# A mixture-of-experts and spectral-attention layer on one core: gathers released in pairs in the expert loop, and a longer, rarer GpSimd memset between the gathers of the tail

## The chip, the cores and the metric

The kernel runs on one core of a Trainium2 chip. The metric is the time of one execution in microseconds on the device. TensorE does the matrix multiplications, VectorE and ScalarE the elementwise work, and GpSimd (called POOL in the rows) issues the indirect DMAs, which gather rows of a table in HBM by a list of row numbers.

## What is computed

The input is 4 batches of 512 tokens with 256 features. It is normalised, and the output is the sum of the input, an attention branch and a feed-forward branch:

```
xn = layernorm(x)
# attention branch: per head of 16, unit spectra of q and kv, kv summed over time
q, kv  = xn @ W_q.T, xn @ W_kv.T          # 16 heads of 16
qf, kf = fft(q)/|fft(q)|, cumsum(fft(kv)/|fft(kv)|, time)
attn   = ifft(qf * kf).real @ W_o.T
# feed-forward branch: 2 shared experts, and the 6 best of 32 routed experts a token
gates  = top-6 of softmax(xn @ router_w + router_b), renormalised
ffn    = mean_shared(expert(xn)) + sum_e gates[:, e] * expert_e(xn)
expert = relu(xn @ w1 + b1) @ w2 + b2     # 256 -> 176 -> 256
out    = x + attn + ffn
```

## The kernel before, in words

The work has three stages.

**The start.** The input is loaded, normalised and split into two 16-bit parts, the router is evaluated, and each token is given six places in a list that is sorted by expert. The list is cut into 127 blocks (`NBLK`) of 128 rows, each for one expert. The split tokens go to a table in HBM, `xs_dram`.

**The loop** goes over the 127 blocks. GpSimd gathers the 128 tokens of a block from `xs_dram` into one of 13 buffers `xg` (`XRING`). TensorE transposes them (`transposes`, semaphore `s_T`), VectorE copies them out, TensorE applies the first layer, ScalarE the rectifier, VectorE splits the result, TensorE applies the second layer, and ScalarE scales it into one of 4 buffers `yb` (semaphore `s_Y`), from which the SyncE queue stores it to a second table, `y_dram`. Before gather `blk` GpSimd waits for the block whose buffer it reuses (`s_Y`, from block 13) and, from block 5, for the transposes up to block `blk - 5` (`s_T >= blk - AHEAD`, `AHEAD = 4`). VectorE and ScalarE also split the raw weights of later experts during the first third of the loop (lines 483 and 794).

**The tail** begins when all blocks are stored. It has 16 tiles of 128 tokens (`NT`). For each tile GpSimd gathers the tile's rows from `y_dram`, six gathers (`TOPK`) of 128 rows of 1 KB, into one of four sets of buffers (`rows`, semaphore `s_r`). VectorE adds the six to the tile's sum (line 905), mixed with the attention of the batch (lines 841 to 891), and then adds what TensorE makes of attention, shared experts and biases (line 908); SyncE stores the tile. Before the first gather of a tile GpSimd waits until the rows of the tile four before are added (`s_sum`). After every second gather stands a memset of a small tile of its own, `pause`, which nothing reads; from the second on each memset waits for the one before (`s_pause`). Each engine runs its instructions in the order in which they are written.

Of the kernel before, what the change touches and what calls it, by code (L numbers as in the profile page):

```python
# [25 lines left out]
F32, F16, I32, U16, U8 = mybir.dt.float32, mybir.dt.float16, mybir.dt.int32, mybir.dt.uint16, mybir.dt.uint8  # L26

P = 128
B, S, D = 4, 512, 256
TOK = B * S  # L30
NT = TOK // P
# [11 lines left out]
SH = len(SHC)  # L43
TOPK = 6
# [4 lines left out]
NPROD = 3  # L49
# [27 lines left out]
def build(nc, a, out):  # L77
# [6 lines left out]
    with ctx:  # L84
        def sb(name, shape, dt):
            return ctx.enter_context(nc.sbuf_tensor(name, shape, dt))

        def sem(name):
            return ctx.enter_context(nc.semaphore(name))

        def cut(t, at, words, dt=F32, rows=P):

            v = t[0:rows, at:at + words]
            return v if dt == F32 else v.bitcast(dt)
# [3 lines left out]
        XR = sb("XR", [P, NT * D], F32)  # L98
# [6 lines left out]
        yb = cut(XR, 0, RING * D).rearrange("p (r n) -> p r n", r=RING)  # L105
        XR_SLOTS = (NT * D - RING * D) // (XROW // 2)

        SR = sb("SR", [P, NT * D], F32)
        xs = cut(SR, 0, NT * D, F16).rearrange("p (t h d) -> p t h d", t=NT, h=2)
        xT = cut(SR, 0, NT * D, F16).rearrange("p (c t) -> p c t", c=2 * KD)  # L110
        xT_hi, xT_lo = xT[:, 0:KD, :], xT[:, KD:2 * KD, :]
# [89 lines left out]
        std, rstd, rstd1, t16a, t16b = (sb(n, [P, NT], F32) for n in ("std", "rstd", "rstd1", "t16a", "t16b"))  # L201
        rwc = sb("rwc", [P, KD, E], F32)
        warm = sb("warm", [P, 1], F32)
        pause = sb("pause", [P, 32], F32)
        gates = sb("gates", [P, NT, E], F32)
        m8 = sb("m8", [P, NT, 8], F32)
        cnt, nblk, cum, first = (sb(n, [P, E], F32) for n in ("cnt", "nblk", "cum", "first"))
# [49 lines left out]
        s_pause = sem("s_pause")  # L257
# [21 lines left out]
        AHEAD = 4  # L279
# [19 lines left out]
        def rows_added(b, tt):  # L299

            return added(b - (tt < LATE), "rows", (tt - LATE) % TB, TOPK - 1)
# [17 lines left out]
        def high_done(step):  # L319

            return 4 * min(step + 1, POOL_STEPS) + 2 * max(0, step + 1 - POOL_STEPS)

        def stored(r):

            return 16 * len(range(r, NBLK, RING))
# [14 lines left out]
        def split(step):  # L340

            raw = [raw_first(step), raw_second(step)]
            if step == NW - 1:
                return [(raw[0], cut(W1, step * G1, G1 // 2, F16), cut(W1, step * G1 + G1 // 2, G1 // 2, F16)),
                        (raw[1], w2sh, w2sl)]
            both = [cut(W1, step * G1, G1, F16).rearrange("p (e s n) -> p e s n", e=GS, s=2),
                    cut(W2, step * G2, G2, F16, rows=HC).rearrange("p (e s n) -> p e s n", e=GS, s=2)]
            return [(r.rearrange("p (e n) -> p e n", e=GS), w[:, :, 0, :], w[:, :, 1, :]) for r, w in zip(raw, both)]
# [25 lines left out]
        with nc.Block() as block:  # L374
# [43 lines left out]
            @block.gpsimd  # L418
            def _(eng):

                eng.wait_ge(s_log, 1)
                eng.memset(again, 1.0).then_inc(s_again, 1)
                eng.wait_ge(s_again, 1)
                eng.memset(again.rearrange("p (e t) -> p e t", e=E)[:, :, 0], 0.0).then_inc(s_again, 1)

                for g in range(B):
                    t = slice(g * TB, (g + 1) * TB)
                    eng.wait_ge(s_xh, g + 1)
                    eng.tensor_tensor(xs[:, t, 1, :], xn[:, t, :], xs[:, t, 0, :], ALU.subtract).then_inc(s_xs, TB)
                def low(step):  # L430
                    eng.wait_ge(s_wh, high_done(step))
                    for raw, w_hi, w_lo in split(step):
                        eng.tensor_tensor(w_lo, raw, w_hi, ALU.subtract).then_inc(s_wp, 1)

                eng.wait_ge(s_exp, 2)
                eng.tensor_tensor(gates[:, :, :], prb[:, :, :], mask, ALU.mult).then_inc(s_prod, 1)
                for step in range(POOL_STEPS):
                    low(step)
                eng.wait_ge(s_rcp, 1)
                eng.tensor_tensor(gates[:, :, :], gates[:, :, :], t16b[:, :].unsqueeze(2).to_broadcast([P, NT, E]),  # L440
                                  ALU.mult).then_inc(s_gates, 1)

                eng.wait_ge(s_lists, 2)
                eng.wait_ge(s_xsd, 16)
                eng.wait_ge(s_gd, 16)
                for blk in range(NBLK):
                    if blk >= XRING:
                        eng.wait_ge(s_Y, blk - XRING + 1)
                    if blk > AHEAD:
                        eng.wait_ge(s_T, blk - AHEAD)  # L450
                    eng.indirect_dma_start(  # L451
                        out=xg[blk % XRING].bitcast(U16), out_offset=None, in_=xs_dram,
                        in_offset=bass.IndirectOffsetOnAxis(ap=token_of[:, blk:blk + 1], axis=0)).then_inc(s_g[blk % XRING], 16)

                for r in range(RING):
                    eng.wait_ge(s_yd[r], stored(r))
                eng.wait_ge(s_L, NBLK)
                for t in range(NT):
                    r = t % ROWS
                    eng.wait_ge(s_sum, rows_added(t // ROWS - 1, r))  # L460
                    for k in range(TOPK):
                        eng.indirect_dma_start(  # L462
                            out=rows[r][k], out_offset=None, in_=y_dram,
                            in_offset=bass.IndirectOffsetOnAxis(ap=row_of[:, t, k:k + 1], axis=0)).then_inc(s_r[r], 16)
                        if k % 2 == 1:
                            if t or k > 1:
                                eng.wait_ge(s_pause, TOPK // 2 * t + k // 2)
                            eng.memset(pause[:, :], 0.0).then_inc(s_pause, 1)

            @block.scalar  # L470
            def _(eng):
# [778 lines left out]
```

## Time and profile before

| | us |
|---|---|
| median of 3 runs | 454.82 |
| lowest and highest of the 3 | 444.83 and 616.82 |
| profiled execution, its time | 446.3 |
| profiled execution, its span | 444.5 |

The span runs from the first to the last instruction of the trace. All rows below are of the profiled execution, whose own time is 1.8 us above its span and 1.5 us above the lowest of the three runs.

### The profile page before, as it was taken

The page shows a single profiled execution, that of the slowest core. Times are in us where ns is not written, and L with a number is a line of the kernel's source. Part 1 is how long each engine was busy: PE and PEld are TensorE (multiplying, and loading weights), DVE is VectorE, ACT ScalarE, POOL GpSimd, SP SyncE. Part 2 cuts the span into 40 slices and gives each one's busy share as a digit, 9 for nine tenths or more (in the row PEclk, how much of TensorE's full clock was granted, in tenths as well). Part 3 has the DMA queues.
Part 4 walks back from the last instruction along what each step waited for, and adds up shares of the span by engine and source line. Part 5 has one row for each costly group of instructions (what it writes and reads, how often), then busy time and mean ns, then how long its engine had stood idle before and what let it go on. Part 6 is the DMA issues. An engine that isn't in the chain of part 4 may idle for free.

```text
span 444.5 us, 11174 instructions
## 1 busy us (share of the span) xinstructions
PE 360.5 (81%) x3670; PEld 293.1 (66%) x3670; DVE 327.3 (74%) x811; ACT 246.5 (55%) x552; POOL 262.2 (59%) x287
## 2 busy tenths in 40 slices
PE   5926295589999999999999999992699979947346
PEld 3423163588889999999999999942366746735124
DVE  2799997699998776777777777602898948638841
ACT  3476385588986678666666667752364415403100
POOL 0087103766667565555555557048888888888840
PEclk9976555699999999999999999997699968986687
DMA  7999882358878765665656656374334333334321
GB/s 232 302 242 298 298 266 78 92 151 199 216 147 237 224 184 168 178 178 178 178 178 178 179 169 197 113 244 136 93 94 121 109 107 106 94 106 119 104 86 47
DMA packets 53738, 73.64 MB, mean 166 GB/s; under 512 B 17461, under 2 KB 42071, under 8 KB 53687
## 3 DMA queue, kind: packets, MB, share of 16 engines
q1 hardware_dynamic: 37984, 38.78, 28.9%
q0 software_dynamic: 10704, 31.32, 25.5%
q10 hardware_dynamic: 4999, 2.88, 2.4%
q8 instruction: 30, 0.49, 0.5%
q14 instruction: 21, 0.17, 0.1%
HBM read 49.75 MB, written 21.10 MB: 159 GB/s over the span
## 4 chain that ended last, share of the span: by engine, by line
PE 43%; DVE 22%; POOL 20%; issue 9%; ACT 3%; DMA 3%; POOLq 0%; ACTq 0%; DVEq 0%
PE ps L1050 15%; PE ps L1067 15%; POOL W L462 11%; DVE W L794 5%; PE ps L1026 5%; POOL GR L462 5%; POOL TR L462 3%; PE ps L1014 2%; DVE XR L699 2%; DVE TR L822 2%; PE ps L1149 2%; DVE W L905 2%; DMA W<-y_dram,row_of 1%; PE ps L946 1%; DVE XR L771 1%
## 5 line engine op out<-in xcount | busy, mean ns | idle before, releaser
L451 POOL DMA_INDIRECT XR<-xs_dram,token_of x100 | 103.4, 1034 | 79.9 <-issue 40.1
L1050 PE MATMUL ps<-TR,W 128*88 128x128 f16 x1524 | 107.5, 221 | 0.6 <-DVE TR L813 0.6
L1067 PE MATMUL ps<-W,TR 88*128 x762 | 104.0, 272 | 3.3 <-DVE TR L822 3.3
L1050 PEld LDWEIGHTS ps<-TR,W 128*88 x1524 | 101.5, 121 | 2.3 <-DVE TR L813 0.9
L576 ACT ACTIVATE TR<-ps,b1s 88x128 f32<-88x128 f32 x254 | 78.6, 359 | 26.1 <-PE ps L1050 24.7
L462 POOL DMA_INDIRECT W<-y_dram,row_of x56 | 61.4, 1096 | 28.6 <-DMA y_dram<-XR 15.6
L1067 PEld LDWEIGHTS ps<-W,TR 88*128 88x128 f16 x762 | 68.9, 97 | 11.8 <-issue 3.0
L813 DVE COPY TR<-ps 128x512 f16<-128x512 f16 x127 | 53.2, 419 | 28.0 <-PE ps L1026 28.0
L586 ACT ACTIVATE XR<-ps,XR 128x256 f32<-128x256 f32 x100 | 47.4, 474 | 24.5 <-PE ps L1067 23.0
L822 DVE TENSOR_TENSOR TR<-TR 88x256 f16<-88x256 f32 x127 | 54.9, 432 | 4.3
L1026 PE MATMUL ps<-ch,XR 128*128 128x128 f16 x400 | 39.7, 223 | 9.9 <-DVE TR L813 5.1
L818 DVE CAST TR<-TR 88x256 f16<-88x256 f32 x127 | 37.6, 296 | 4.8 <-ACT TR L576 4.2
L905 DVE TENSOR_TENSOR W<-W 128x256 f32<-128x256 f32 (+1 forms) x56 | 23.2, 414 | 20.8 <-DMA W<-y_dram,row_of 19.8
L451 POOL DMA_INDIRECT TR<-xs_dram,token_of x27 | 27.1, 1004 | 15.1 <-issue 10.0
L1026 PEld LDWEIGHTS ps<-ch,XR 128*128 128x128 f16 x400 | 27.0, 100 | 11.6 <-issue 10.7
L1149 PE MATMUL ps<-bwh,W 128*128 128x256 f16 x96 | 22.1, 309 | 14.4 <-DVE W L884 7.6
L462 POOL DMA_INDIRECT GR<-y_dram,row_of x24 | 27.1, 1129 | 5.7 <-issue 5.5
L483 ACT ACTIVATE W<-W 128x704 f16<-128x704 f32 (+1 forms) x30 | 26.1, 913 | 4.6 <-DVE W L794 4.5
L1130 PE MATMUL ps<-cf,W 128*128 128x128 f32 x32 | 7.0, 390 | 24.8 <-ACT W L636 24.8
L1014 PE MATMUL ps<-XR 128*128 128x128 f16 x96 | 17.7, 352 | 11.3 <-ACT XR L527 9.8
L794 DVE SCALAR_TENSOR_TENSOR W<-W 128x704 f16<-128x704 f32 (+1 forms) x26 | 26.0, 1050 | 0.8 <-ACT W L483 0.8
L1014 PEld LDWEIGHTS ps<-XR 128*128 128x128 f16 x96 | 11.7, 129 | 17.6 <-DVE XR L771 11.5
(153 smaller groups left out, 562.3 us busy)
## 6 DMA issues: line engine op xcount, KB each, us to landing
y_dram<-XR SPq DMA_DIRECT2D x127, 128.0 KB
W<-in_w SPq DMA_DIRECT2D x30, 352.0 KB
XR<-in_x SPq DMA_DIRECT2D x4, 512.0 KB, 7.6
xs_dram<-SR ACTq DMA_DIRECT2D x1, 2048.0 KB, 29.6
W<-in_x SPq DMA_DIRECT2D x1, 2048.0 KB, 9.8
out<-W SPq DMA_DIRECT2D x16, 128.0 KB
XR<-xs_dram,token_of POOLq DMA_INDIRECT x100, 3.2
GR<-in_w SPq DMA_DIRECT2D x3, 352.0 KB, 17.8
```

The source lines that it names most:

```text
L451: eng.indirect_dma_start(out=xg[blk % XRING].bitcast(U16), out_offset=None, in_=xs_dram, in_offset=bass.IndirectOffsetOnAxis(ap=token_of[: ...
L462: eng.indirect_dma_start(out=rows[r][k], out_offset=None, in_=y_dram, in_offset=bass.IndirectOffsetOnAxis(ap=row_of[:, t, k:k + 1], axis=0 ...
L576: eng.activation(h32[:, r, m, :], ps_h[blk % 3][:, m * P:(m + 1) * P], ACT.Relu, bias=bias[m], scale=1.0 / SC).then_inc(s_R, 1)
L586: eng.activation(yb[:, slot, :], ps_y[blk % 3], ACT.Copy, scale=share).then_inc(s_Y, 1)
L794: eng.scalar_tensor_tensor(w_lo, raw, SC, w_hi, ALU.mult, ALU.subtract).then_inc(s_wd, 1)
L813: eng.tensor_copy(xgT[:, blk % RING, :, :].rearrange("p c s -> p (c s)"), ps_x[blk % 2]).then_inc(s_X, 1)
L818: eng.tensor_copy(h_hi[:, blk % RING, :, :], h32[:, blk % RING, :, :]).then_inc(s_C, 1)
L822: eng.tensor_tensor(h_lo[:, blk % RING, :, :], h32[:, blk % RING, :, :], h_hi[:, blk % RING, :, :], ALU.subtract).then_inc(s_S, 1)
L1014: eng.matmul(ps[7][:, 0:P], oh_slot[:, r, :, k], oh_blk[:, r, :, k], start=(t == 0 and k == 0), stop=(t == NT - 1 and k == TOPK - 1)).then ...
L1026: ins = eng.transpose(ps_x[blk % 2][:, c * P:(c + 1) * P], xg[r][:, c * P:(c + 1) * P], ident16)
L1050: ins = eng.matmul(ps_h[blk % 3][:, m * P:(m + 1) * P], w1[m, k, part], xgT[:, r, x_part, :], start=(j == 0), stop=(j == 3 * KD - 1))
L1067: ins = eng.matmul(ps_y[blk % 3], h[:, r, m, :], w2[m, part], start=(j == 0), stop=(j == 5))
```

## The change

There are three edits. In the loop, a gather of an odd block no longer waits for transposes: only gathers of even blocks wait for `s_T`, as before, and the odd one follows directly. In the tail the memset stands after every third gather instead of every second, so there are 32 instead of 48. The tile it sets has 448 columns instead of 32, and lies in a stretch of `XR` that held buffers of the loop and is not used in the tail.

```diff
+        pause = cut(XR, (NPROD + SH) * S, 448)
+        assert (NPROD + SH) * S + 448 <= NT * D
...
-        pause = sb("pause", [P, 32], F32)
...
                 for blk in range(NBLK):
                     if blk >= XRING:
                         eng.wait_ge(s_Y, blk - XRING + 1)
-                    if blk > AHEAD:
+                    if blk > AHEAD and blk % 2 == 0:
                         eng.wait_ge(s_T, blk - AHEAD)
...
-                        if k % 2 == 1:
-                            if t or k > 1:
-                                eng.wait_ge(s_pause, TOPK // 2 * t + k // 2)
-                            eng.memset(pause[:, :], 0.0).then_inc(s_pause, 1)
+                        if k % 3 == 2:
+                            if t or k > 2:
+                                eng.wait_ge(s_pause, 2 * t + k // 3)
+                            eng.memset(pause, 0.0).then_inc(s_pause, 1)
```

On GpSimd in the loop, the instructions of the first gathers read as follows before (`xN` counts instructions in a row with the same waits):

```order
L451 DMA XR<-xs_dram,token_of 128x576 [waits s_gd,s_xsd,s_lists]
L451 DMA XR<-xs_dram,token_of 128x576 x4
L451 DMA XR<-xs_dram,token_of 128x576 [waits s_T] x5
L451 DMA TR<-xs_dram,token_of 128x576 [waits s_T] x3
L451 DMA XR<-xs_dram,token_of 128x576 [waits s_T,s_Y] x10
```

And of the changed kernel, whose lines are numbered two higher:

```order
L453 DMA XR<-xs_dram,token_of 128x576 [waits s_gd,s_xsd,s_lists]
L453 DMA XR<-xs_dram,token_of 128x576 x5
L453 DMA XR<-xs_dram,token_of 128x576 [waits s_T]
L453 DMA XR<-xs_dram,token_of 128x576
L453 DMA XR<-xs_dram,token_of 128x576 [waits s_T]
L453 DMA XR<-xs_dram,token_of 128x576
L453 DMA TR<-xs_dram,token_of 128x576 [waits s_T]
```

The gathers stand in the same order; every second one has lost its wait for the transposes.

On GpSimd at the start of the tail, where gathers into `W` (the first two sets of buffers) alternate with the memset, before:

```order
L462 DMA W<-y_dram,row_of 128x256 [waits s_yd3,s_L,s_yd2,s_sum,s_yd1,s_yd0]
L462 DMA W<-y_dram,row_of 128x256
L468 MEMSET pause 128x32
L462 DMA W<-y_dram,row_of 128x256 x2
L468 MEMSET pause 128x32 [waits s_pause]
```

And of the changed kernel:

```order
L464 DMA W<-y_dram,row_of 128x256 [waits s_yd3,s_L,s_yd2,s_sum,s_yd1,s_yd0]
L464 DMA W<-y_dram,row_of 128x256 x2
L470 MEMSET XR 128x448
L464 DMA W<-y_dram,row_of 128x256 x3
L470 MEMSET XR 128x448 [waits s_pause]
```

The six gathers of a tile now stand in two groups of three with a wide memset behind each, instead of three groups of two with a narrow one. No other engine's instructions are changed.

## Rows read from the trace of the kernel before

**Rows 1.** The page: busy time of engines, slices of the span, the chain by engine.
```profile
PE 360.5 (81%) x3670; PEld 293.1 (66%) x3670; DVE 327.3 (74%) x811; ACT 246.5 (55%) x552; POOL 262.2 (59%) x287
POOL 0087103766667565555555557048888888888840
PE 43%; DVE 22%; POOL 20%; issue 9%; ACT 3%; DMA 3%; POOLq 0%; ACTq 0%; DVEq 0%
```

**Rows 2.** Busy time by window: steady loop, a piece of it, whole tail; engines named in row one.
```profile
core 0: us, PE busy (x) PEld busy (x) DVE busy (x) ACT busy (x) POOL busy (x), PEclk, DMA share, GB/s
136.00:284.00 148.00, 147.40 (x2076) 141.34 (x2077) 112.46 (x302) 104.91 (x286) 86.70 (x91) 1.00 0.62 181
260.00:273.00 13.00, 13.00 (x187) 12.49 (x185) 10.06 (x27) 9.05 (x26) 9.96 (x10) 1.00 0.63 186
294.20:428.80 134.60, 100.68 (x612) 66.51 (x609) 90.32 (x178) 45.43 (x81) 112.15 (x144) 0.82 0.40 119
```

**Rows 3.** The same tail window, gathers of line 462 alone (POOL busy, count).
```profile
294.20:428.80 134.60, 105.50 (x96) 0.82 0.40 119
```

**Rows 4.** Waits within the tail window: POOL's gathers, then VectorE's (total, times, longest).
```profile
POOL W L462 <- issue: 12.7, 53, 0.3
POOL GR L462 <- issue: 5.5, 23, 0.3
POOL TR L462 <- issue: 3.8, 16, 0.3
POOL W L462 <- DVE W L905: 0.3, 2, 0.2
DVE W L905 <- DMA W<-y_dram,row_of: 29.1, 5, 14.3
```

**Rows 5.** Timeline of POOL, regular part of the tail (start, duration, instruction, idle before).
```profile
359.07 0.95 POOL L462 DMA_INDIRECT W<-y_dram,row_of  x1 [0.31 <-issue]
360.02 0.14 POOL L468 MEMSET pause<- 128x32 f32 x1
360.32 0.95 POOL L462 DMA_INDIRECT W<-y_dram,row_of  x1 [0.17 <-issue]
361.58 0.95 POOL L462 DMA_INDIRECT W<-y_dram,row_of  x1 [0.30 <-issue]
```

**Rows 6.** Memsets of GpSimd by line (count: min/median/max ns, first and last start, form).
```profile
L468 POOL MEMSET pause<- x48: 138/143/150, 296.4 to 428.6; 128x32 f32 x48
L422 POOL MEMSET TR<- x1: 636/636/636, 22.0 to 22.0; 128x512 f16 x1
L424 POOL MEMSET TR<- x1: 412/412/412, 22.6 to 22.6; 128x32 f16 x1
```

**Rows 7.** Timeline: the longest gather, and VectorE's work beside it.
```profile
374.90 4.42 POOL L462 DMA_INDIRECT W<-y_dram,row_of  x1 [0.30 <-issue]
...
375.00 0.69 DVE L869 TENSOR_TENSOR TR<-W 128x512 f32<-128x512 f32 x1
375.60 0.42 DVE L905 TENSOR_TENSOR W<-W 128x256 f32 x1
375.94 0.69 DVE L872 TENSOR_TENSOR XR<-W 128x512 f32<-128x512 f32 x1
...
378.41 0.42 DVE L908 SCALAR_TENSOR_TENSOR W<-ps,W 128x256 f32 x1
```

**Rows 8.** The loop's gathers by line: durations, and who waited for them.
```profile
L451 POOL DMA_INDIRECT XR<-xs_dram,token_of x100: 941/945/2827, 72.7 to 277.6; - x100
  PE ps L1026: 4.6, 2
DMA to landing us min/median/max: 2.7/3.2/5.4
```

**Rows 9.** The end: last gather, its landing and VectorE after it, and TensorE's last work.
```profile
427.69 0.95 POOL L462 DMA_INDIRECT W<-y_dram,row_of  x1 [0.30 <-issue]
...
430.54 1.00 DVE L905 TENSOR_TENSOR W<-TR,W 128x256 f32<-128x256 f32 x2 [4.19 <-DMA W<-y_dram,row_of]
...
441.53 0.42 DVE L908 SCALAR_TENSOR_TENSOR W<-ps,W 128x256 f32<-128x256 f32 x1 [2.18 <-PE ps L1149]
```

## The prediction

> **What bounds the kernel now.** I read the page first, then windows of busy time, then GpSimd's own timeline. On the page TensorE has the most busy time, and GpSimd only 59%; but its slices are full in the last third of the span [rows 1]. The shares are means over stages, so I split them. In the loop TensorE is busy 147.4 of 148 us [rows 2]: there it is the bound. In the tail, from 294.2 to 428.8 us, TensorE and VectorE are busy 101 and 90 of 134.6 us, and GpSimd 112 [rows 2]. That looks like slack, but the list of waits shows that GpSimd waits for nobody there: nearly all its idle time is "issue", 92 times at most 0.3 us, and the three waits put down to VectorE's additions are 0.2 us at most, the same gap that stands behind every memset. VectorE on the other hand waits 29 us for gathered rows [rows 4]. So gathers and the gaps between them are the tail, one after the other, and the chain that ends last runs through GpSimd for 20% of the span [rows 1].
>
> I can rebuild that time. An undisturbed gather takes 0.95 us. Between two gathers are 0.30 us of nothing, or a memset of 0.14 and then 0.17 us: 0.305 us either way [rows 5]. 96 gathers take 105.5 us [rows 3] and the 95 gaps between them 29.0; together 134.5, which is the window. 96 undisturbed gathers would take 91.2, so 14.3 us are stretching. The longest gather shows where it comes from: it takes 4.42 us while VectorE runs instructions with two inputs in SBUF without a break, and ends about 0.9 us after VectorE comes to one that reads PSUM [rows 7].
>
> **The change part by part.** *The loop.* An odd gather loses its wait and follows the even one after 0.95 + 0.30 = 1.25 us, instead of after one block of TensorE, some 1.57 us (148 us over 2076 matmuls of 22 a block, about 94 blocks [rows 2]). It comes 0.3 us earlier, into a buffer that is free anyway. A gather lands in 3.2 us by the median and 5.4 at most [rows 8], and is issued nearly five blocks, over 7 us, ahead of its use. TensorE waited for gathers only twice, 4.6 us in all [rows 8], at the start of the list, where the waits are not changed. Nothing is to be gained. Can it cost? Gathers close behind one another can disturb VectorE. The trace has such a stretch: from 260 to 273 us ten gathers run close together (9.96 us of them and the gaps are the 13 us), and TensorE stays busy 13.00 of 13.00 us [rows 2]. I take 0, with 1 us either way for the first third of the loop, where VectorE has weights to split as well.
>
> *48 narrow memsets go.* Each gap has the same 0.305 us with or without one [rows 5], so removing them saves nothing. The cover was the issue of the next gather, 0.30 us. A wide memset loses that cover.
>
> *32 wide memsets come.* One follows the last gather, and is off the path. 31 lie between gathers. What is one? The trace has no memset of 448 columns in 32-bit. Its nearest rows are 143 ns for 32 columns and 636 ns for 512 columns of 16 bits [rows 6]. By columns that is (636 - 143) / 480 = 1.03 ns each, and 143 + 416 x 1.03 = 571 ns. By 32-bit words the wide one has 256, so 2.2 ns a word and 143 + 416 x 2.2 = 1,058 ns. On the other side, another memset of 32 columns right behind the wide one took 412 ns [rows 6], so both may have been held up by something of their time; by the slope between these two, 0.47 ns a column, it is 143 + 194 = 337 ns. I take 571, which treats a column as a column.
>
> What of it is added to the gap? Either the next gather is prepared while the memset runs, and the gap is the memset alone, 0.57 us; or the 0.17 us behind a memset stay, and it is 0.57 + 0.17 = 0.74. The trace can't separate these, since the narrow memset ends before the 0.30 us are over. The gap grows by 0.27 or by 0.43 us, times 31: 8.2 or 13.5 us. The middle is 10.9. With the other durations: 337 ns gives 0.03 to 0.20 us and 1 to 6 us in all; 1,058 ns gives 0.75 to 0.92 and 23 to 29 us.
>
> The Trainium skill (GPSIMD Engine Reference, section 3.1) has simple loops of GpSimd at 1.03 cycles an element, at 1.2 GHz. By that page's figure a memset of 448 columns is an estimated 0.50 us, and the sum would be 6 to 11 us. No row here has that memset alone.
>
> *The waits on s_pause* ask for a memset three gathers back, done some 3 us before. They cost nothing. *The wait for the slot* (`s_sum`) gets looser: GpSimd is later, VectorE has more time.
>
> *The stretching* of 14.3 us depends on how gathers fall against VectorE's runs. With a slower GpSimd the pattern shifts. I leave it at 14.3 and give it 4 us either way, since the one long gather alone is 3.5 us of it [rows 7].
>
> *The end* behind the last gather is 2.9 us to the first addition, and then additions, TensorE and the last store up to 444.5 [rows 9]. It is not touched.
>
> **The sum.** Against the profiled execution's own time: 446.3 + 0 (loop) + 0 (narrow memsets) + 10.9 (wide memsets) + 0 (end) = 457.2, so 457. That execution lies 1.5 us above the lowest of the three runs and 8.5 below their median; the three spread far more than that, so I work from the execution that I can take apart, and compare with it. 2% of it is 8.9 us, about what a measurement of this kernel can tell from no change. The forecast is 2.4% slower.
>
> **The rivals.**
>
> *The memset is cheap or hidden* (no difference). If it takes 0.34 us and the next gather is prepared beside it, the tail grows by 1 to 6 us: 447 to 452 us. For it: the gap is the same to a hundredth with and without the narrow memset [rows 5], so something does run beside it. Against it: that cover is only 0.30 us wide, and the only wide memset in the trace took twice as long [rows 6]. 0.27, up to 453.
>
> *The memset costs by the word* or keeps its own tail: 23 to 29 us, 469 to 475. For it: 32-bit elements are twice as wide as those of the one row. Against it: the narrow one with 32-bit elements is the quickest of the three [rows 6]. In between lies a memset that is itself held up by VectorE. VectorE is busy 90 of 134.6 us [rows 2]; if it stretched the 31 memsets as it does the gathers (14.3 on 91.2 us, 16%), they would cost 3 us more. The narrow ones show nothing of it: 48 of them between 138 and 150 ns [rows 6]. 0.12 for all of this, from 465 up.
>
> By the Trainium skill (SBUF — State Buffer, section "Who interferes with whom") a VectorE instruction with two SBUF inputs contends with GpSimd instructions that read SBUF, and not with one that only writes it. A memset only writes, so by that page this middle case does not come about. The rows of the narrow memsets agree.
>
> *The longer pause clears the stretching* (faster). The place is where VectorE runs two-input instructions without a break, as it does for at least 3.4 us beside the longest gather [rows 7]. If GpSimd stands in a pause while VectorE gets on with that run, and then finds it idle, up to 14.3 us of stretching go. From the point where more goes than the memsets add, 10.9 us, the kernel gets faster: at best 446 + 10.9 - 14.3 = 443 us, or 434 if the memsets are cheap too. Against it: a pause is half a microsecond, so even such a run is mostly met by gathers, and two of three gaps stay short. 0.08 for faster at all.
>
> *The loop's edit does something after all:* in that case TensorE shows new waits for gathers or for VectorE in the loop. I see no place for over 1 us.
>
> **How the numbers follow.** The forecast, 8 to 14 us with the 4 of the stretching around it, has 0.53; the cheap memset 0.27; the dear one 0.12; faster 0.08. The range leaves out the 0.08 of faster, and the 0.12 of the dear one but for its near end: 447 to 469 us. For the three outcomes the bound is 455.2 us. Of the forecast's 0.53 I put 0.46 above it, with the dear case that is 0.58 slower by over 2%. Within 2% are the rest of the forecast and the cheap case, 0.34. Faster by over 2% is under 437.4, which needs the last rival at its best along with a cheap memset: 0.04; the other 0.04 go to within 2%, which is then 0.38.
>
> **What the profile would show.** Rightly: in the timeline of GpSimd a memset of about 0.57 us behind every third gather, and the next gather 0 to 0.17 us behind its end; the tail's window some 146 us long instead of 134.6; "issue" still the only idle time there; the sum of the gathers near 105 us; the loop's window unchanged, with pairs of gathers 1.25 us apart every 3.1 us. The forecast is wrong if the memset is under 0.4 us, if the gather starts before the memset has ended, or if the 96 gathers take well under 100 or over 112 us.

## The result and the profile after

The changed kernel takes 457.44 us (median of 10 runs) against 446.45 for the kernel before in runs beside it (10 runs). The ratio is 1.0282, 95% interval 1.0231 to 1.0333: slower by 10 to 15 us. Runs that a disturbed state of the chip lengthened are left out of the ratio.

The profiled execution after took 459.31 us, with a span of 457.5 us, 13.0 us more than before. Lines 462, 468 and 905 of before are 464, 470 and 907 now. This is the timeline of GpSimd in a regular part of the tail, which answers to [rows 5] (start, duration, instruction, idle before):

```profile
370.05 0.50 POOL L470 MEMSET XR<- 128x448 f32 x1
370.71 0.95 POOL L464 DMA_INDIRECT W<-y_dram,row_of  x1 [0.17 <-issue]
371.96 0.95 POOL L464 DMA_INDIRECT W<-y_dram,row_of  x1 [0.30 <-issue]
373.21 0.95 POOL L464 DMA_INDIRECT W<-y_dram,row_of  x1 [0.30 <-issue]
374.16 0.49 POOL L470 MEMSET XR<- 128x448 f32 x1
```

Every third gap is now 0.49 + 0.165 = 0.65 us, and the other two are 0.305 as before. All 32 memsets are alike (min/median/max ns), although 19 of them overlap an instruction of VectorE with two SBUF inputs:

```profile
L470 POOL MEMSET XR<- x32: 485/490/496, 298.3 to 441.6; 128x448 f32 x32
```

The windows of the steady loop and of the whole tail, and then the gathers of the tail alone, answer to [rows 2, 3]:

```profile
136.00:284.00 148.00, 146.88 (x2066) 140.43 (x2064) 111.16 (x299) 103.13 (x282) 85.42 (x90) 1.00 0.66 179
294.80:441.60 146.80, 104.75 (x612) 68.62 (x609) 90.74 (x178) 45.47 (x81) 122.17 (x127) 0.79 0.38 109
```

```profile
294.80:441.70 146.90, 107.12 (x96) 0.79 0.37 109
```

TensorE and VectorE did the same work in a longer tail; GpSimd's busy time grew with it. The waits show that GpSimd again waits for nobody, and that VectorE waits for it longer (total, times, longest; compare [rows 4]):

```profile
POOL W L464 <- issue: 14.7, 55, 0.3
POOL GR L464 <- issue: 6.2, 24, 0.3
POOL TR L464 <- issue: 3.6, 15, 0.3
POOL TR L464 <- DVE W L907: 0.2, 1, 0.2
DVE W L907 <- DMA W<-y_dram,row_of: 28.8, 6, 14.5
DVE W L907 <- DMA GR<-y_dram,row_of: 12.0, 3, 4.9
```

So the 13.0 us can be laid out. The tail's window is 146.8 us long, where the prediction had some 146. The tail's first gather starts at 294.8 instead of 294.2: 0.6. The gaps are 64 x 0.305 + 31 x 0.651 = 39.7 instead of 29.0 us: 10.7. The gathers are 107.1 instead of 105.5: 1.6. From the last gather's end to the end of the span it is 15.9 us in both.

The gathers of 107.1 us hold three of over 3 us. The longest began when VectorE was in a run of two-input instructions, as in [rows 7], and ended 0.9 us after VectorE came to one that reads PSUM:

```profile
354.85 5.58 POOL L464 DMA_INDIRECT GR<-y_dram,row_of  x1 [0.30 <-issue]
...
358.25 0.42 DVE L907 TENSOR_TENSOR W<-W 128x256 f32<-128x256 f32 x1
358.59 0.69 DVE L886 TENSOR_TENSOR W<-XR,W 128x512 f16<-128x512 f32 x1
359.19 0.42 DVE L907 TENSOR_TENSOR W<-W 128x256 f32<-128x256 f32 x1
359.52 0.42 DVE L910 SCALAR_TENSOR_TENSOR W<-ps,W 128x256 f32<-128x256 f32 x1
```

### The profile page after: what moved, and what is told of

It reads as the page before. It is cut to its first block, busy times and chain, and to the rows that moved or that the text cites. A ratio compares the mean times of both kernels' runs of the same rounds, so it can differ in the third digit from the quotient of the medians.

```text
span 457.5 us, 11101 instructions
## 1 busy us (share of the span) xinstructions
PE 364.1 (80%) x3670; PEld 294.9 (64%) x3670; DVE 327.1 (71%) x811; ACT 245.8 (54%) x552; POOL 270.2 (59%) x271
## 4 chain that ended last, share of the span: by engine, by line
PE 40%; POOL 24%; DVE 19%; issue 8%; DMA 4%; ACT 3%; POOLq 0%; ACTq 0%; DVEq 0%
PE ps L1052 14%; PE ps L1069 14%; POOL W L464 12%; POOL GR L464 5%; DVE W L796 5%; PE ps L1028 5%; POOL TR L464 4%; POOL XR L470 3%; PE ps L1016 2%; DVE XR L701 2%; DVE TR L824 2%; DMA XR<-xs_dram,token_of 2%; PE ps L1151 2%; DMA W<-y_dram,row_of 1%; PE ps L948 1%
## 5 line engine op out<-in xcount | busy, mean ns | idle before, releaser
L453 POOL DMA_INDIRECT XR<-xs_dram,token_of x100 | 100.8, 1008 | 81.9 <-PE ps L1028 37.7
L464 POOL DMA_INDIRECT W<-y_dram,row_of x56 | 59.1, 1055 | 30.2 <-DMA y_dram<-XR 15.6
L1151 PE MATMUL ps<-bwh,W 128*128 128x256 f16 x96 | 23.6, 323 | 18.2 <-DVE W L910 10.4
L453 POOL DMA_INDIRECT TR<-xs_dram,token_of x27 | 27.3, 1010 | 16.5 <-PE ps L1028 11.6
L464 POOL DMA_INDIRECT GR<-y_dram,row_of x24 | 30.7, 1281 | 6.2 <-issue 6.2
L1151 PEld LDWEIGHTS ps<-bwh,W 128*128 (+1 forms) x96 | 11.3, 118 | 23.1 <-DVE W L910 10.6
```

What stands on the lines that cost most here:

```text
L453: eng.indirect_dma_start(out=xg[blk % XRING].bitcast(U16), out_offset=None, in_=xs_dram, in_offset=bass.IndirectOffsetOnAxis(ap=token_of[: ...
L464: eng.indirect_dma_start(out=rows[r][k], out_offset=None, in_=y_dram, in_offset=bass.IndirectOffsetOnAxis(ap=row_of[:, t, k:k + 1], axis=0 ...
L1151: ins = eng.matmul(ps[4 + tt % 2][:, 0:D], lhs, rhs, start=(j == 0), stop=(j == len(parts) - 1))
```

## The experiments

### The loop's edit alone

```diff
-                    if blk > AHEAD:
+                    if blk > AHEAD and blk % 2 == 0:
```

> The loop's edit alone; the tail keeps its narrow memsets behind every second gather. Theory (the memsets are the whole loss): no change, ratio 0.997 to 1.003, TensorE still busy 147 of 148 us in the steady loop. Rival (the pairs cost something in the loop, where the changed kernel's tail began 0.6 us later): the tail begins later than 294.2 us by 0.6 us or more, ratio above 1.001; the rest of the loss would then be smaller than 12 us.

Measured: ratio 1.0011 (0.9979 to 1.0042). The profiled execution's tail began at 297.0 us, 2.8 later than before. TensorE was busy 145.6 us in the steady window, and had one wait for a gather that the kernel before did not have there:

```profile
136.00:284.00 148.00, 145.64 (x2033) 139.15 (x2031) 109.70 (x294) 101.64 (x277) 84.85 (x90) 0.99 0.66 178
PE ps L1026 <- DMA XR<-xs_dram,token_of: 1.9, 1, 1.9
149.46 0.40 PE L1026 MATMUL ps<-ch,XR 128*128 128x128 f16 x4 [1.89 <-DMA XR<-xs_dram,token_of]
```

The wait stands 9 us behind the start of the fourth of SyncE's transposing DMAs (line 399), which read `xs_dram` too. Between 141 and 147 us the DMA engines moved 130 GB/s here and 240 before, and the gathers issued there landed after 8.1 us by the median and not 3.1 (the window of before and of this run, then the gathers issued from 139 to 147 us, in the same order):

```profile
141.00:147.00 6.00, 6.00 (x88) 5.77 (x87) 4.62 (x12) 4.18 (x13) 3.56 (x5) 1.00 1.02 240
141.00:147.00 6.00, 6.00 (x88) 5.75 (x86) 4.50 (x12) 4.08 (x12) 3.58 (x4) 1.00 1.06 130
XR<-xs_dram,token_of POOLq DMA_INDIRECT x5, 3.1
XR<-xs_dram,token_of POOLq DMA_INDIRECT x5, 8.1
```

All four traces with the loop's edit (this one, the changed kernel, and the widths 896 and 128 below) show this: 130 to 147 GB/s from 141 to 147 us, landings in the loop of up to 6.8 to 8.1 us, and a wait of TensorE of 0.5 to 1.9 us between 148 and 151 us. None of the seven traces without the edit does: 240 to 268 GB/s, landings of up to 4.9 to 5.5 us, and no wait there. (The trace without any memset has one of 0.4 us at 265 us.) So in the traces the edit costs a wait at this one place; how pairs of gathers make those transfers slow was not tested. In this trace TensorE's granted clock was then 0.50 from 150 to 153 us, which adds to the lateness; after the waits of the other three it stayed at 1.00.

The expectation's two sides were not exclusive: the ratio is inside the theory's range, the late tail and the ratio above 1.001 are the rival's signs, and the 147 of 148 us of busy TensorE were missed. Over the runs the edit moves nothing that can be told apart. A cost of up to 1.9 us (0.42%) stays inside the interval.

### The tail's edit alone

The other half of the diff: the memset of 448 columns behind every third gather, with the loop as before.

> The tail's edit alone; the loop's gathers keep all their waits. Theory (the memsets are the whole loss): 31 gaps of 0.65 instead of 0.305 us, 10.7 us, and with the stretching about 12: ratio 1.024 to 1.030, like the changed kernel. Rival (the loop's edit takes part): ratio at or under 1.02.

Measured: ratio 1.0304 (1.0244 to 1.0364), which is the changed kernel's. The gaps of its trace are 39.7 us and the gathers these:

```profile
294.00:440.70 146.70, 106.84 (x96) 0.79 0.37 109
```

So the tail's edit accounts for the loss within the noise, and the rival, a ratio of 1.02 or less, is out.

### The place alone: a narrow memset behind every third gather

```diff
-                        if k % 2 == 1:
+                        if k % 3 == 2:
...
                             eng.memset(pause[:, :], 0.0).then_inc(s_pause, 1)
```

> The kernel before with its narrow memset of 32 columns behind every third gather instead of every second. Theory (it is the width that costs, not the place): gaps stay 0.305 us everywhere, ratio 0.997 to 1.003. Rival (groups of three gathers meet VectorE worse and stretch more): all gathers of the tail together above 107 us, ratio above 1.004.

Measured: ratio 0.9989 (0.9950 to 1.0028). Gaps 28.9 us as before, gathers 101.6. So it is the width and not the place.

### No memset at all

```diff
-                        if k % 2 == 1:
-                            if t or k > 1:
-                                eng.wait_ge(s_pause, TOPK // 2 * t + k // 2)
-                            eng.memset(pause[:, :], 0.0).then_inc(s_pause, 1)
```

> The kernel before without any memset in the tail. Theory (a narrow memset is free): 95 gaps of 0.304 us, ratio 0.997 to 1.003. Rival (a narrow memset costs some of its 0.14 us): up to 47 x 0.14 = 6.6 us faster, ratio 0.985. Second question, on the three times far above the rest: if the memsets hold back something rare, runs of this kernel show times over 600 us at least as often as the kernel before, 2 in 10 so far.

Measured: ratio 0.9983 (0.9943 to 1.0024). The 95 gaps are 29.0 us, the same as with 47 narrow memsets in them. A narrow memset is free. All 12 runs lay between 440.9 and 447.4 us; the rival's ratio of 0.985 is out. The second question stays open: the expectation speaks of three far times and 2 in 10. In the 10 runs beside the changed kernel, the kernel before had 616.8 and 1904.3 us; in its 29 runs beside these four experiments it had none, so nothing here can link them to memsets.

### The wide memset behind every second gather

```diff
-        pause = sb("pause", [P, 32], F32)
+        pause = cut(XR, (NPROD + SH) * S, 448)
```

> The kernel before, with the memset of 448 columns behind every second gather (48 of them, 47 on the path; the loop as before). Theory (each wide memset adds 0.346 us to its gap, and gathers are the tail): 47 x 0.346 = 16.3 us of gaps, and some 2 to 4 us of stretching as with the 31, so 461 to 465 us, ratio 1.036 to 1.047. Rival (long pauses are partly given back by less stretching): ratio under 1.03, all gathers of the tail together under 101 us.

Measured: ratio 1.0426 (1.0336 to 1.0517), 18.9 us. The gaps are 45.2 us, 16.3 more than before, as expected. The gathers are 103.4 us: the 2 to 4 us more of stretching that were expected do not show in this trace, and its stretch behind the last gather is 18.0 instead of 15.9 us (see the next experiment). The rival wanted a ratio under 1.03 and gathers under 101 us, and is out on both.

### Twice the width

```diff
-        pause = cut(XR, (NPROD + SH) * S, 448)
+        pause = cut(XR, (NPROD + SH) * S, 896)
```

> The changed kernel with 896 columns instead of 448. Theory (0.83 ns a column, serial, with 0.165 us behind): a memset of 0.86 us and gaps of 1.03 us, 31 x 0.72 = 22.4 us of gaps over the kernel before, 467 to 472 us, ratio 1.052 to 1.062. Rival (a part of a long memset hides under the issue of the next gather): gaps under 0.95 us, ratio under 1.045.

Measured: ratio 1.0693 (1.0629 to 1.0757). The single memset and its gap are as expected, 0.86 and 1.03 us:

```profile
311.16 0.95 POOL L464 DMA_INDIRECT W<-y_dram,row_of  x1 [0.30 <-issue]
312.10 0.86 POOL L470 MEMSET XR<- 128x896 f32 x1
313.13 0.95 POOL L464 DMA_INDIRECT GR<-y_dram,row_of  x1 [0.17 <-issue]
```

But the time grew by 30.8 us where the gaps give 22.3; the expected ratio of up to 1.062 was too low. The profiled span is 27.8 us longer than before: 22.3 of gaps, 2.5 of gathers (108.0 in all), 0.9 of a later start of the tail, and 2.0 behind the last gather. The other 3 us are the yardstick: the profiled execution of before, at 446.3 us, is itself 2.3 us above the median of the runs beside this experiment, 444.0, and the profiled one of this kernel 0.7 below its own. The 2.0 us behind the last gather are TensorE's clock. The rows are that stretch in the kernel before, in the changed kernel and in this one (window, TensorE busy first, granted clock third from the end):

```profile
428.60:444.50 15.90, 7.16 (x42) 4.63 (x42) 4.07 (x10) 0.00 (x0) 0.17 (x2) 0.79 0.13 42
441.60:457.50 15.90, 7.15 (x42) 4.63 (x42) 4.07 (x10) 0.00 (x0) 0.50 (x2) 0.70 0.13 42
454.40:472.30 17.90, 9.16 (x42) 5.45 (x42) 4.07 (x10) 0.00 (x0) 0.86 (x2) 0.60 0.12 38
```

The same 42 matmuls take 7.2 us in the first two and 9.2 in the third. The clock's share in a row is a mean over idle time too, so what counts is the clock while they run. In all three TensorE takes up work again at 0.50, which is 1.2 GHz. Before and after, it is back at 1.00 (2.4 GHz) for the last 26 of them; here it is still at 0.50 from 466.3 to 468.3 us and at 1.00 only for the last 6. Why it rises later in some executions is open. The traces of the tail's edit alone (18.0 us), of the wide memset behind every second gather (18.0) and of the last experiment (18.2) lost the same 2 us.

### A width between

```diff
-        pause = cut(XR, (NPROD + SH) * S, 448)
+        pause = cut(XR, (NPROD + SH) * S, 128)
```

> The changed kernel with 128 columns instead of 448. If nothing of a memset past its first 0.14 us hides (0.83 ns a column, then 0.165 us), the memset takes 0.22 us and its gap is 0.38 us: 31 x 0.08 = 2.5 us of gaps over the kernel before, ratio 1.003 to 1.012. If up to 0.30 us hide and the 0.165 us belong to long memsets only, the gap stays 0.305 us and the ratio is 0.997 to 1.003.

Measured: ratio 1.0105 (1.0052 to 1.0159). The memset takes 0.22 us and its gap 0.384:

```profile
342.21 0.94 POOL L464 DMA_INDIRECT W<-y_dram,row_of  x1 [0.30 <-issue]
343.14 0.23 POOL L470 MEMSET XR<- 128x128 f32 x1
343.54 0.95 POOL L464 DMA_INDIRECT W<-y_dram,row_of  x1 [0.17 <-issue]
```

Nothing past 0.14 us hides. The gaps sum to 31.4 us, 2.5 more than before. The runs say 2.3 to 7.1 us, so 2.5 is at the low end. This kernel has the loop's edit too: in its trace TensorE waits 1.5 us for a gather, the tail begins 2.0 us later than before, and the gathers take 109.4 us, with three over 3 us. That execution, 454.2 us, is the slowest of the seven, whose median is 448.1.

### Two columns

```diff
-        pause = sb("pause", [P, 32], F32)
+        pause = sb("pause", [P, 2], F32)
```

> The kernel before with a memset of 2 columns instead of 32, one look at the gaps. If the gap were memset plus 0.165 us at every width, a memset 25 ns shorter would give gaps of 0.28 us. If the issue of a gather after a gather takes 0.304 us at least, the gap stays 0.304 us and 32 columns are just what fits under it.

One run: 442.06 us. The memset takes 0.118 us, and the idle time behind it is 0.19 instead of 0.17, so that the gap is 0.304 us again:

```profile
364.89 0.12 POOL L468 MEMSET pause<- 128x2 f32 x1
365.20 0.95 POOL L462 DMA_INDIRECT W<-y_dram,row_of  x1 [0.19 <-issue]
366.46 0.95 POOL L462 DMA_INDIRECT W<-y_dram,row_of  x1 [0.30 <-issue]
```

So there are two bounds on a gap: 0.304 us from the end of the gather before, and 0.165 us from the end of a memset between. Which one ends last decides, and 32 columns is by chance the width at which both end together (0.143 + 0.165 us).

### VectorE's second SBUF input taken away

```diff
-                        eng.tensor_tensor(p_lo[:, c, bass.ds(b * S, S)], prod32[:, c, :], p_hi[:, c, bass.ds(b * S, S)],
-                                          ALU.subtract).then_inc(s_pl, 1)
+                        eng.scalar_tensor_tensor(p_lo[:, c, bass.ds(b * S, S)], ps[4][:, D:D + 1].to_broadcast([P, S]), 0.0,
+                                                 prod32[:, c, :], ALU.mult, ALU.mult).then_inc(s_pl, 1)
```

The same is done to `hs_lo`, 24 instructions in all.

> The kernel before, with VectorE's 24 subtractions of two SBUF inputs (the low parts of products and of shared units, about 0.69 us each) replaced by instructions of the same shape with one SBUF and one PSUM input that write zero; so the low parts of attention and shared experts are left out of the result. Theory (gathers stretch where VectorE reads two SBUF inputs): the gathers beside these instructions take 0.95 us, all gathers of the tail together fall from 105.5 to some 97 to 101 us, ratio 0.98 to 0.992. Rival (gathers stretch for another reason, such as VectorE being busy at all or the DMA engines): gathers beside them still take 1.2 us and more, sum 104 to 106, ratio 0.997 to 1.003.

Measured: ratio 0.9926 (0.9881 to 0.9970). The replaced instructions take as long as those that they replace, first of before and then of the experiment:

```profile
L884 DVE TENSOR_TENSOR W<-XR,W x12: 679/683/690, 328.3 to 419.6; 128x512 f16<-128x512 f32 x6, 128x512 f32 x6
```

```profile
L884 DVE SCALAR_TENSOR_TENSOR W<-ps,XR x12: 674/676/680, 328.1 to 412.2; 128x512 f16<-128x512 f32 x6, 128x512 f32 x6
```

And the gathers of the tail fall from 105.5 us [rows 3] to 97.1, with none over 1.85 us:

```profile
294.20:420.40 126.20, 97.14 (x96) 0.82 0.43 126
```

The expectation spoke of the gathers beside these instructions. The timelines of both engines give them. The 16 gathers here that overlap one of lines 879 and 884 in time take 16.5 us, 1.2 at most, which is 1.3 us more than 0.95 each; in the five traces with narrow or no memsets 13 to 16 such gathers take 4.0 to 8.3 us more than 0.95 each. The gathers that overlap only other instructions with two SBUF inputs are stretched by 4.7 us here and by 4.8 to 6.2 there. So the gain is where the second input went. And in all eleven traces no gather that overlaps no such instruction, 380 of them, took over 0.95 us. The sum of 97.1 us is also below the 101.4 to 105.5 of those five, and nearer the 91.2 of undisturbed gathers.

VectorE's instructions were as long as before; what 24 of them lacked was a second input from SBUF. That is what stretches a gather. (The replacements also are of another operation and write zeros; this was not varied by itself.) Of the 8.4 us of gathers the execution's span gained only 5.9, since the stretch behind the last gather was 18.2 us here. The measured ratio just misses the expected 0.98 to 0.992, and its interval reaches down from the rival's 0.997, so it is the gathers and not the ratio that decide.

## Why the prediction was right

**The bound.** GpSimd's gathers and gaps are the tail, and what is added to a gap is added to the time. The experiments confirm it at four doses: 2.5, 10.7, 16.3 and 22.3 us of gaps gave 4.7, 12.5 to 13.5, 18.9 and 30.8 us. Each time at least the gaps came out, never less. The sum itself forecast 2.4% and 2.8% was measured, 12.5 us instead of 10.9. That 457.2 us stands beside a measured median of 457.44 is closer than the working deserves: the execution it starts from has longer gathers (105.5 us) than three of the four other traces with narrow or no memsets (101.4 to 101.8), and the terms that were left at no change grew.

**The loop: 0.** Right within what was measured, -0.2% to +0.4%. The reason given for it has a hole: it took landings of 5.4 us at most, all over the loop, against gathers issued over 7 us ahead, and saw no new wait. With the edit they reach 7.0 us in the changed kernel's trace and 8.1 in that of the edit alone, beside the fourth transposing DMA, and all four traces with it show TensorE waiting there, 0.5 to 1.9 us. The stretch from 260 to 273 us from which the prediction judged pairs holds no such DMA.

**The narrow memsets: 0.** Right, and shown by removing them and by making them narrower.

**The wide memset: 10.9 us.** The size was right, 10.7, but by two errors against each other. The duration was taken as 571 ns from a row of another type; it is 490. And the gap was taken at the middle between the memset alone and the memset with 0.17 us behind it; all of the 0.17 stays. So 0.571 + 0.083 = 0.654 was forecast, and 0.490 + 0.165 = 0.655 was measured. That the two cancel is luck; the serial gap, the mechanism, was one of the two that it allowed. The better reading was in the trace: the idle time behind each of 47 narrow memsets was the same. The Trainium skill's figure (GPSIMD Engine Reference, section 3.1), 1.03 cycles an element at 1.2 GHz, gives 0.86 ns a column. The widths 32, 128, 448 and 896 with minima of 138, 218, 485 and 858 ns give 0.83, one cycle, so page and runs nearly agree, and its estimate of 0.50 us was the better one.

**The stretching: left at 14.3 us, 4 either way.** It is 15.9 in the profile after. The mechanism was only argued from [rows 7]; the last experiment shows it. The traces with narrow, very narrow or no memsets, with either loop, have gathers of 101.4, 101.6, 101.8, 104.7 and 105.5 us; the five with memsets of 128 columns or more have 103.4, 106.8, 107.1, 108.0 and 109.4. The difference, some 4 us, is in the gathers that overlap lines 879 and 884: stretched by 4.0 to 8.3 us in the first five and by 9.0 to 14.2 in the others, while those beside other two-input instructions are not stretched more (4.8 to 6.2 against 3.3 to 6.1). So longer pauses seem to make gathers meet that run of VectorE worse, and not better, as the rival of a faster kernel had it. With one trace each this is a hint, and why it should be so is open. It could account for the 2 to 3 us by which the runs exceed the gaps, but so could TensorE's clock behind the last gather, which took 2 us in three of the five traces with wide memsets and in none of the five others.

**The rivals.** The cheap memset fell: its cover does not grow with it. The dear memset fell: 448 columns of 32 bits took 0.49 us, not 1.06. That a memset is itself held up by VectorE fell too: 485 to 496 ns in all 32. The Trainium skill has it that an instruction of GpSimd that only writes is not held up by two-input instructions of VectorE (SBUF — State Buffer, section "Who interferes with whom"), and the memsets agree. The same section infers that two-input instructions leave the writing of a DMA's descriptors alone too; the gathers here, one of them 5.58 us beside such a run, were held up all the same, and the measurement decides. But a gather also reads its row numbers from SBUF (`row_of`), so it may be that reading which is held up; no run separates the two.

## What to carry to other kernels

When an engine has modest busy time but its idle time is all "issue" and never a wait for another engine, as GpSimd in this tail, suspect it as the bound: count its instructions and gaps, and price an edit by what it adds to a gap. Here a small instruction between two gathers was free only while it ended within the fixed gap; find how much idle time follows it, since that stays when the instruction grows. In this kernel work with two SBUF inputs on VectorE cost the gathers beside it time, and replacing one input by PSUM is worth trying where GpSimd is the bound.

## What the runs showed of the hardware

- A gather on GpSimd is followed by the next one 0.304 us later at the earliest, and by 0.165 us behind the end of a memset; a memset costs 0.11 us and then 0.83 ns for a 32-bit column.
- A gather of GpSimd can take over 5 us instead of 0.95 (5.58 in the rows above) beside VectorE instructions of 0.4 to 0.7 us each that read two SBUF inputs one after the other. Those instructions stay as short as ever, and 380 gathers with no such instruction beside them took 0.95 us at most.
- A write-only memset was not stretched beside the same instructions: 485 to 496 ns in all 32.
- The stretch behind the last gather took 15.3 to 16.0 us in some traces and 17.9 to 18.2 in others; in the three rows above the difference is how long TensorE's granted clock stays at 0.50 (1.2 GHz) once it works again.
